# Delta rule scan: chunks of 64 tokens with a two-block forward substitution in place of chunks of 32, filter windows turned on TensorE, and a slot table for the order of the engines

### What is the reference?

```python
q, k, v = (silu(short_conv4(h @ W.T)) for each of Wq, Wk, Wv)
beta = sigmoid(h @ Wb.T)
# delta rule, chunk = 32
q, k = l2norm(q), l2norm(k); v, kb = v * beta, k * beta
A = where(tri, 0, -kb @ k.T)                    # of each chunk
for i in range(1, chunk): A[i, :i] += A[i, :] @ A[:, :i]
T = A + eye(chunk);  u = T @ v;  w = T @ kb
def step(S, (qi, ki, ui, wi)):
    attn = where(tri_s, 0, qi @ ki.T)
    u_i = ui - wi @ S
    o = qi @ S + attn @ u_i
    return S + ki.T @ u_i, o
delta = scan(step, 0, chunks)                   # 16 chunks one after another
short, longp = fir(v, 3 taps), fir(v, 63 taps)  # causal, one filter for each feature
gate_in = [h, mean and variance of short, longp, delta, v for each head]
probs = softmax((gelu(gate_in @ w1.T + b1) @ w2.T + base) / temp); floored, renormed
out = rmsnorm(sum_i probs_i * path_i) @ Wo.T;  x = x + ga * out
# then: layernorm, q, k, v of widths 128, 64, 32, 16 for the four quarters of the tokens, 8 heads, softmax attention
```

### Which lines change?

The scan's chunk becomes 64 tokens, so that there are 8 steps. The 32x32 inverses are made as before; the two blocks of a 64-token chunk are joined by a forward substitution on TensorE (first half, cross term, second half, and a transpose of w), four tiles each. k and v are turned to tokens on partitions by TensorE transposes instead of VectorE's, and a step's k^T u contracts over 64 tokens. The state becomes a block-diagonal 128x128 matrix, so w S and q S take one matmul each for all heads. The output of a tile comes with features on partitions and is turned by VectorE. The windows of the long filter no longer go through DRAM: v has 64 zero columns ahead of it, sixteen TensorE transposes make the windows, and four ScalarE copies take them out of PSUM. The table of lags is replaced by one that gives every stage of every tile, the scan's stages too, a slot number; each engine walks the slots in order. The rest of the diff gives names, PSUM banks and buffers that follow from this.

```diff
-VROWS = C * (NC - 1) + WIN
+PAST = WIN - C
...
-LAGS = dict(
-    delta_path=(1, 0, 0, 0),
-    delta_stats=(3, 1, 1, 2),
...
+    delta_stats=(111, 153, 220, 302),
...
+    take_v=(400, 438, 475, 555),
...
+    split1=(386, 433, 469, 548),
+    rest2=(395, 439, 475, 554),
+    stack=(480, 559),
+    take_stack=(494, 573),
+    take_stack_dve=(513, 592),
+    first_half=(5, 10, 55, 60),
+    take_first=(12, 17, 61, 66),
+    cross=(17, 22, 66, 71),
+    take_cross=(25, 29, 73, 78),
+    second_half=(30, 35, 77, 97),
+    take_solved=(36, 45, 84, 103),
+    turned=(47, 51, 89, 109),
+    take_turned=(51, 54, 92, 112),
+    scan_w=(-1, 82, 102, 126, 142, 172, 222, 271),
...
-WU_FIRST = 3
...
-        rr, wu = (t[:].rearrange("p (c k d) -> p c k d", k=2, d=C) for t in (RR, WU))
-        attnT, uC, S = sb("attnT", T), sb("uC", T), sb("S", T)
+        RR, RD, WU = sb("RR", NC * 2 * C), sb("RD", 2 * H * 2 * C), sb("WU", NT * 2 * D)
+        WH, gram, vN, TD, WT = sb("WH", 2 * H * 2 * C), sb("gram", T), sb("vN", T), kk, A
+        dN = vN
+        rr = RR[:].rearrange("p (c k d) -> p c k d", k=2, d=C)
+        wh, rd = (t[:].rearrange("p (t h k d) -> p t h k d", t=2, h=H, k=2) for t in (WH, RD))
+        wu = WU[:].rearrange("p (t k h d) -> p t k h d", t=NT, k=2, h=H)
+        attnT, S = sb("attnT", 2 * T), sb("S", 2 * D)
         tree = [sb(f"tree{i}", T) for i in range(2)]
...
-        v_dram = nc.dram_tensor("v_padded", (VROWS, D), F32, kind="Internal").ap()
...
-
-        wu_bank = lambda p: bank[4 + p % 2][:, 0:2 * 2 * C].rearrange("p (c k d) -> p c k d", c=2, k=2)
-        NP = NC // 2
-
-        out_bank = lambda t: bank[(6, 1)[t % 2]][:, 0:P]
-        wS = lambda c: bank[7][:, 2 * C * (c % 2):2 * C * (c % 2) + C]
-        ku = lambda c: bank[7][:, 4 * C + 2 * C * (c % 2):4 * C + 2 * C * (c % 2) + C]
...
-        def at_half(half, stages):
-
-            for t in reversed(range(NT)):
-                for name, stage in stages.items():
-                    if half == 2 * TC * (t + 1) + LAGS[name][t]:
-                        stage(t)
-
-
-        of_last = lambda stage: lambda t: stage(t) if t == NT - 1 else None
-        of_early = lambda stage: lambda t: stage(t) if t in TURNED[:-1] else None
-
+        long_chunk = lambda ap, t, p: ap[:, P * t + 2 * C * p:P * t + 2 * C * (p + 1)]
+
+        LC = 2 * C
+        NL = T // LC
+        WINDOW_BANKS = (4, 5, 6, 7)
+        by_head = lambda first_col, n, width: psum[:, 4:8, first_col:first_col + n * width].rearrange("p h (t i) -> p h t i", i=width)
+        of_head = lambda ap, width: ap.rearrange("p (t h i) -> p h t i", h=H, i=width)
+
+        out_bank = lambda t: bank[(7, 1)[t % 2]][:, 0:P]
+        wS, kU = bank[6][:, 0:D], bank[6][:, 2 * D:3 * D]
+
+        solve_bank = lambda t: bank[(5, 0)[t % 2]][:, 0:2 * D].rearrange("p (h k d) -> p h k d", h=H, k=2)
+        gram_bank = lambda t: bank[(5, 0)[t % 2]][:, 2 * D:4 * D].rearrange("p (h k d) -> p h k d", h=H, k=2)
+        wt_bank = lambda t: bank[(5, 0)[t % 2]][:, 2 * D:3 * D]
+
...
-
-                sp.wait_ge(s("v_chunked"), 1)
-                for h in range(H):
-                    sp.dma_start(v_dram[LONG - 1:LONG - 1 + T, DH * h:DH * h + DH].rearrange("(c i) d -> i c d", i=C),
-                                 cm(p_val[V])[heads[h]]).then_inc(s("v_stored"), 16)
-                sp.wait_ge(s("v_stored"), 16 * H)
-                sp.wait_ge(s("v_zeros_above"), 16)
-                sp.wait_ge(s("v_zeros_below"), 16)
-                sp.dma_start(win[0:WIN, :].rearrange("p (c d) -> p c d", d=D),
-                             bass.AP(v_dram.tensor, 0, [[D, WIN], [C * D, NC], [1, D]])).then_inc(s("win_loaded"), 16)
 
                 for t in range(TURNED[0]):
                     for r in range(3):
...
+                for t in range(NT):
+                    pe.wait_ge(s("h_ready"), t // 2 + 1)
+                    if t == 0:
+                        pe.wait_ge(s("modF_ready"), 1)
+                    m = pe.matmul(bank[0][:, P + H * t:P + H * t + H], tile(hT, t), second[:, SECOND["wbeta"]], start=True, stop=True)
+                m.then_inc(s("beta_made"), 1)
 
...
+                                m = pe.matmul(bank[4 + h][heads[q], C * t:C * t + C],
+                                              k_chunk[heads[h]], k_chunk[heads[h]], start=True, stop=True)
+                m.then_inc(s("kk_made"), 1)
+
+                pe.wait_ge(s("wtap2_ready"), 1)
+                convolve(2, bank[2]).then_inc(s("v_made"), 1)
+
+                pe.wait_ge(s("A_ready"), 1)
+                for t in range(NT):
+                    for p in range(2):
                         for h in range(H):
-                            m = pe.matmul(half_bank(6, n)[heads[h], C * c:C * c + C], k_chunk[heads[h]], k_chunk[heads[h]], start=True, stop=True)
-                    m.then_inc(s("kk_made"), 1)
-                pe.wait_ge(s("wtap2_ready"), 1)
-                convolve(2, bank[4]).then_inc(s("v_made"), 1)
+                            m = pe.matmul(bank[4 + h][LC * p:LC * p + LC, 2 * P + C * t:2 * P + C * t + C], long_chunk(kF, t, p)[heads[h]],
+                                          chunk(kF, TC * t + 2 * p + 1)[heads[h]], start=True, stop=True)
+                m.then_inc(s("gram_made"), 1)
                 pe.wait_ge(s("wtap0_ready"), 1)
                 pe.wait_ge(s("k_ready"), 2)
...
-                for c in range(NC):
-                    for h in range(H):
-                        m = pe.matmul(bank[7][heads[h], C * c:C * c + C], chunk(kF, c)[heads[h]], chunk(qF, c)[heads[h]], start=True, stop=True)
-                m.then_inc(s("kq_made"), 1)
-
+                pe.wait_ge(s("v_past_filled"), 1)
+                pe.wait_ge(s("v_ready"), 1)
+                pe.wait_ge(s("gram_ready"), 1)
+                for n, b in enumerate(WINDOW_BANKS):
+                    for c in range(4 * n, 4 * n + 4):
+                        m = pe.transpose(bank[b][0:WIN, D * (c % 4):D * (c % 4) + D], vPast[:, C * c:C * c + WIN], ident)
+                    m.then_inc(s("windows_turned"), 1)
+
+                for t in range(NT):
+                    m = pe.transpose(tile(bank[2], t), tile(vF, t), ident)
+                m.then_inc(s("v_turned"), 1)
...
                 busy(WARM[2], 1)
                 pe.wait_ge(s("toep_loaded"), 16)
-                pe.wait_ge(s("win_loaded"), 16)
+                pe.wait_ge(s("windows_taken"), len(WINDOW_BANKS))
                 for j in range(DH):
                     for h in range(H):
                         ch = DH * h + j
@@ -542,49 +572,80 @@
                                       win[0:WIN, ch:ch + D * (NC - 1) + 1:D], start=True, stop=True)
                 m.then_inc(s("long_made"), 1)
 
-
-                def make_wu(p, parts=range(4)):
-                    for n in parts:
-                        i, of_u = divmod(n, 2)
-                        c = 2 * p + i
-                        if p >= 2 and n == 0:
-                            pe.wait_ge(s("U_ready"), p - 1)
+                for t in range(NT):
+                    for p in range(2):
                         for h in range(H):
...
+                                          long_chunk(qF, t, p)[heads[h]], start=True, stop=True)
+                m.then_inc(s("kq_made"), 1)
+
+
...
+                def first_half(t):
+                    if t >= 2:
+                        pe.wait_ge(s("WT_ready"), t - 1)
+                    elif t == 1:
+                        pe.wait_ge(s("scaled_inverse"), 2)
+                    for p in range(2):
+                        rows = slice(LC * p, LC * p + C)
+                        for h in range(H):
+                            m = pe.matmul(solve_bank(t)[rows, h], chunk(TD, H * t + h)[rows], rr[rows, H * t + h], start=True, stop=True)
+                    m.then_inc(s("first_solved"), 1)
+
+                def cross(t):
+                    pe.wait_ge(s("first_taken"), t + 1)
+                    for p in range(2):
+                        rows, after = slice(LC * p, LC * p + C), slice(LC * p + C, LC * p + LC)
+                        for h in range(H):
+                            m = pe.matmul(gram_bank(t)[after, h], chunk(gram, H * t + h)[rows], wh[rows, t % 2, h], start=True, stop=True)
+                    m.then_inc(s("cross_made"), 1)
+
+                def second_half(t):
+                    pe.wait_ge(s("rest_ready"), t + 1)
+                    for p in range(2):
+                        after = slice(LC * p + C, LC * p + LC)
+                        for h in range(H):
+                            m = pe.matmul(solve_bank(t)[after, h], chunk(TD, H * t + h)[after], rd[after, t % 2, h], start=True, stop=True)
+                    m.then_inc(s("second_solved"), 1)
+
+                def turned(t):
+                    pe.wait_ge(s("U_ready"), t + 1)
+                    pe.transpose(wt_bank(t), wu[:, t, 0].rearrange("p h d -> p (h d)"), ident).then_inc(s("W_turned"), 1)
+
```

(232 more changed lines are left out.)

241 lines of the change are left out of this document (89 added, 152 removed).

### Where does the old version spend its time?

How to read it: one execution, slowest core, us unless ns; L and a number is a source line. 1 busy time by engine, 2 the same in 40 slices (tenths; PEclk the granted TensorE clock), 3 DMA queues, 4 the chain that set the end, 5 groups by cost and what they waited for, 6 DMA issues and landing times.

```text
span 136.3 us, 4138 instructions; the slowest of 8 cores (131.8 to 136.3 us)
## 1 busy us (share of the span) xinstructions
PE 103.0 (76%) x1715; PEld 74.2 (54%) x1716; DVE 86.2 (63%) x304; ACT 56.5 (41%) x135; POOL 43.6 (32%) x78
## 2 busy tenths in 40 slices
PE   6789999991355854865848984634697988999993
PEld 6767643690354743744635853523495776246772
DVE  0644999999994644188596678658697949112021
ACT  3354111960004524515732944752333231777340
POOL 4134300079988889999000000000037000000000
PEclk9999888888655555555555555555556666688888
DMA  4799987326000000000000112534000000000011
GB/s 126 199 233 305 226 228 225 49 81 149 5 5 5 5 2 5 7 0 5 0 7 0 38 42 48 131 81 98 0 0 2 5 0 0 0 0 5 0 38 38
DMA packets 11842, 8.16 MB, mean 60 GB/s; under 512 B 8432, under 2 KB 10960, under 8 KB 11600
## 3 DMA queue, kind: packets, MB, share of 16 engines
q1 hardware_dynamic: 11536, 7.48, 22.2%
q10 hardware_dynamic: 288, 0.43, 1.1%
HBM read 6.60 MB, written 1.34 MB: 58 GB/s over the span
## 4 chain that ended last, share of the span: by engine, by line
PE 44%; DVE 27%; DMA 12%; issue 9%; ACT 5%; SPq 2%; DVEq 0%
DMA early<-in_taps 5%; DMA shared<-v_padded 4%; PE psum L670 4%; PE psum L744 4%; DVE mx_tile L1348 3%; PE psum L597 3%; DMA v_padded<-paths 3%; PE psum L498 3%; PE psum L541 3%; PE psum L572 3%; PE psum L607 3%; PE psum L749 3%; PE psum L776 2%; DVE prod L1276 2%; PE psum L759 2%
## 5 line engine op out<-in xcount | busy, mean ns | idle before, releaser
L1097 POOL TENSOR_TENSOR base<-h,fourth 128x512 f32<-128x512 f32 x1 | 1.3, 1263 | 36.3 <-DVE h L1315 36.3
L468 PE MATMUL psum<-constants 128*128 128x128 f32 x62 | 10.9, 350 | 1.1 <-POOL constants L1015 1.1
L468 PEld LDWEIGHTS psum<-constants 128*128 128x128 f32 x62 | 10.4, 260 | 1.8 <-POOL constants L1015 1.1
L1348 DVE TENSOR_REDUCE mx_tile<-psum 128x2 f32<-128x512 f32 (+4 forms) x16 | 9.9, 648 | 1.9 <-PE psum L694 1.9
L997 ACT ACTIVATE shared<-psum 128x512 f32<-128x512 f32 (+1 forms) x16 | 8.1, 570 | 5.0 <-PE psum L744 3.0
L694 PE MATMUL psum<-early 96*128 96x128 bf16 (+3 forms) x41 | 7.3, 306 | 3.1 <-DVE mx_tile L1348 1.7
L541 PE MATMUL psum<-shared 96*32 96x16 f32 x256 | 3.7, 212 | 6.6 <-issue 3.6
L581 PE MATMUL psum<-uC,kC 32*32 32x32 f32 x120 | 5.2, 245 | 4.6 <-DVE uC L1216 3.2
L488 PE MATMUL psum<-hT,early 128*128 128x512 f32 (+3 forms) x16 | 8.7, 704 | 0.0
L358 ACT ACT_TABLE_LOAD x6 | 7.7, 1283 | 1.7 <-PEq L1523 1.7
L541 PEld LDWEIGHTS psum<-shared 96*32 96x32 f32 x256 | 3.4, 139 | 7.0 <-issue 7.0
(11 more groups left out here) (245 smaller groups left out, 280.9 us busy)
## 6 DMA issues: line engine op xcount, KB each, us to landing
shared<-in_toep SPq DMA_DIRECT2D x1, 1536.0 KB, 14.0
fourth<-in_fourth SPq DMA_DIRECT2D x1, 1098.0 KB, 16.5
early<-in_taps SPq DMA_DIRECT2D x3, 256.0 KB, 6.5
shared<-v_padded SPq DMA_DIRECT2D x1, 768.0 KB, 6.1
third<-in_third SPq DMA_DIRECT2D x1, 711.5 KB, 10.9
early<-qk_slots SPq DMA_DIRECT2D x3, 192.0 KB, 3.1
qk_slots<-parts SPq DMA_DIRECT2D x4, 96.0 KB, 2.3
second<-in_second ACTq DMA_DIRECT2D x1, 289.0 KB, 4.7
```

Source lines behind the costliest of these rows:

```text
L468: pe.matmul(bank[to][:, 3 * P:], constants[:, 0:P], constants[:, 0:P], start=True, stop=True)
L1348: dve.tensor_reduce(mx3[:, t - 1, ns[0]:ns[-1] + 1], bank[MAX_BANKS[i]][:, 0:keys * len(ns)].rearrange("p (m k) -> p m k", k=keys), AX, AL ...
```

### What were the times without the change?

| what | value |
|---|---|
| time, median of 3 | 136.98 us (136.41 to 139.23) |
| the profiled execution's own time | 138.11 us |
| span of its slowest core (4) | 136.3 us |
| spans of the 8 cores | 131.8 to 136.3 us |
| PE busy in the span | 103.0 us (76%), 1715 instructions |
| DVE busy | 86.2 us (63%), 304 instructions |
| ACT busy | 56.5 us (41%) |
| POOL busy | 43.6 us (32%) |

### What did the forecast say?

The prediction took the scan to be bound by sixteen VectorE-TensorE round trips and the order of stages between them. With 0 to 1 us gained ahead and 9 us in the scan, 137 less 9.5 gave 127.5 us, range 120 to 134.

### What happened to the run time?

The edit cost 9.8% of the run time.

The changed kernel takes 150.36 us (median, 150.08 to 150.79) against 137.32 us before: the ratio is 1.098, with a 95% interval of 1.091 to 1.105. It is 13 us slower; 127.5 us was forecast. The times are medians of all executions of a kernel, and the ratios leave out those in which the cores of a die ran in a slower state.

The account below looks back on a forecast made before the run.

Parts of the forecast that it names:

- The first step starts at about the same time, 0 to 1 us gained: Ahead of the scan: the DRAM trip goes, but VectorE's inverse still ends near 40 us; 0 to 1 us gained.
- four hops of substitution: Between VectorE's inverse and the first scan step: four dependent hops, namely first half, cross, second half, copy.
- The scan closes from 41.4 us to 32 or 33 us: First step to last delta path: closes toward VectorE's 27.0 us, stopped by gating in program order; 9 us gained.
- What lies behind it is the same work, 1 us more or less: The 29.2 and 22.9 us behind the scan: same work in similar order, perhaps 1 us more or less.
- The way to the slower side that the prediction named: Substitution and ScalarE copies interleave badly with gating, steps over twice as long, denser tail: about 140 us; slower 0.06.

### Why was the prediction wrong?

**The main cause.** The kernel became 13 us slower because TensorE's program ahead of the first scan step became the path. The first step starts at 58.5 us in place of 42.9 us (+15.6 us), though VectorE ends the inverse at the same time as before, 39.6 against 40.4 us. The start is made up so: the scaled inverse is ready at 41.2 us (0.8 us after the inverse of before), then waits 11.1 us until TensorE has done its earlier program, with the waits for ScalarE's copies in it, then 6.2 us of substitution follow; before, 2.5 us passed between the inverse and the first step. With four edits that shorten this program or its stalls (filler out, beta matmuls behind the k convolution, the substitution's loops exchanged, a 1.1 MB load issued later) the first state copy came 9.5 us sooner on the slowest core and the time fell by 10.1 us, from 150.36 to 140.25 us, about one for one. Of the 15.6 us, 8.5 us are the later start of the long filter and 7.1 us the longer way from there to the first step. The 8.9 us that the scan then gained were mostly given back by 7.3 us lost in the stretch behind it.

**"The first step starts at about the same time, 0 to 1 us gained": this is the step that failed.** The argument looked at the two waits that ended last before the change, VectorE's inverse and the DRAM trip, and added four hops of substitution. It had no term for TensorE's own queue, which before the change had stood idle for 3.04 us ahead of the filter, waiting for the trip's data. But the change put the work of the trip, of VectorE's transposes and of the substitution on that same queue. The parts:

- The filler had filled a DMA wait. Before the change it ended at 31.1 us, and the windows' data came at 34.1 us. With the wait gone its 3.45 us lay on the path; without it the kernel took 146.53 us, 3.8 us less.
- A stall of 3.2 us stands ahead of the q convolution, in which the engine waited for nothing that the profile shows, and the convolution behind it ran mostly at the lower of the two clock levels (granted clock 0.57, 6.4 us; the v convolution ahead of the stall, of the same shape, took 3.7 us at 1.00). With the 1.1 MB load issued later the stall was gone on five of eight cores, and the convolution took 3.69 us there; the time was 147.16 us, 3.2 us less, though the core that set it had kept its stall. So the loads and the stall hang together. The lower clock mostly comes with the stall, but not always: with the beta matmuls moved, two cores with stalls of 2.2 and 3.1 us kept the 3.69 us.
- Turning the windows and the values on TensorE and then waiting for ScalarE to copy them out of PSUM took 4.3 us of TensorE's time, from 32.07 to 36.35 us; before, nothing of this stood in its queue. The transposes were done at 34.4 us; ScalarE came to its copies only at 33.8 us, behind q's activation, a table load of 1.28 us and the norms of k.
- The substitution was counted as four short hops. For the two tiles it is six stages of 16 instructions at about 70 ns each. The four heads share the rows and columns of the array and start one behind the other, where before a group of eight instructions of half the width, its four heads in different rows and columns, started every 0.11 us. With the loops exchanged, so that neighbours lie in different rows and columns, an instruction took 57 ns, and the kernel 147.73 us, 2.6 us less.
- Two more stalls, of 1.98 us in the filter and 1.89 us in k^T q, stand behind the filler; before the change the filter had two, of 2.04 and 1.55 us. A wait of 1.22 us for ScalarE's copies of k^T q follows.

TensorE's timeline before the change, with the filler and two of those groups of eight:

```profile
27.69 3.38 PE L468 MATMUL psum<-constants 128*128 128x128 f32 x24
...
41.53 0.31 PE L554 MATMUL psum<-TI,RR 32*32 32x32 f32 x8
41.64 0.31 PE L554 MATMUL psum<-RR,TI 32*32 32x32 f32 x8
```

What the stalls are is inferred. The changed kernel's trace shows a queue for instructions (q8, 10 packets, 0.16 MB). On it one packet of 16 KB lands during each of the stalls of 3.20, 1.98 and 1.89 us, at 22.7, 44.8 and 48.5 us, and each stall ends 1.4 to 1.6 us later; on all eight cores it is 1.3 to 1.6 us. So they look like the fetching of instructions; no run tried this alone. The Trainium skill's page "Runtime: NRT & Kernel Launch", section "Instruction fetch mechanics", says that an engine's instructions are fetched in blocks over a DMA queue of its own and that the cost at a block's edge is mostly hidden. If the stalls are that fetch, it was not hidden here; the measurement decides.

**"The scan closes from 41.4 us to 32 or 33 us": right in its length, in part by luck.** It took 32.5 us. But the prediction let the stretch close toward VectorE's 27.0 us of work in it, and 6.1 us of that work were no longer there.

**"What lies behind it is the same work, 1 us more or less": wrong by 7.3 us in its first part.** From the last delta path to the turning of the maxima 36.5 us passed in place of 29.2. VectorE's busy time was 27.0 us in the scan and 21.8 us behind it before, and 20.9 and 28.3 us after: the shorter scan left some 6.5 us of the tiles' work behind itself. The maxima are not in it, they take 9.2 and 9.1 us there; what came over are the mixing, norms and splits of tiles (the third norm, for one, runs four times behind the scan in place of two). TensorE's busy time rose there from 20.0 to 27.6 us. So of the 8.9 us that the scan gained, 7.3 us were given back. With the four edits this stretch was again 36.4 us long, so these 7.3 us were still lost in the kernel that came within 1.019 of before. That the slot table's order is to blame, rather than the dependences, was not tried.

The way to the slower side that the prediction named, steps of over twice the length and a tail that gives the time back, was wrong in its first half: a step took 4.1 us on average (32.5 by 8) in place of 2.6 (41.4 by 16), 1.6 times as long. The second half came true in part, with the 7.3 us; the main loss came ahead of the scan.

### What carries over to other kernels?

When a change moves work from DMA or VectorE to TensorE, write down the receiving engine's whole program up to the point where the result is needed, with its filler and its stalls; an idle of 3 us on it is not room for 10 us of new work. A stage that gets shorter while other tiles' work is tied to it, by program order or by what it depends on, leaves that work behind: compare the busy time of the second engine before and after the stage, and not only the length of the stage.

### What did the runs show of the hardware?

VectorE's products with two SBUF inputs depended on GpSimd. The 128x1024 product took 2.10 us in the kernel before and 2.15 us with the four edits, GpSimd being busy in both, and 1.22 us in the changed kernel, where GpSimd was idle then; the 128x1024 sum, with one input, took 1.20 to 1.21 us in all three. With the four edits the cores differ in the same way: 1.22 us on the four on which GpSimd was idle when the product began, 2.15 to 2.30 us on the four on which it was busy. VectorE's and GpSimd's timelines of the slowest core with the four edits:

```profile
34.06 2.15 DVE L1245 TENSOR_TENSOR prod<-RS,early 128x1024 f32<-128x1024 f32 x1
...
36.73 1.21 DVE L1249 TENSOR_REDUCE Wt<-prod 128x64 f32<-128x1024 f32 x1
```

```profile
32.21 2.91 POOL L1109 TENSOR_TENSOR shF<-shF,sh 128x511 f32<-128x511 f32 x2
35.09 1.71 POOL L1123 TENSOR_TENSOR tree<-paths 128x256 f32<-128x256 f32 x1
```

and of the changed kernel:

```profile
31.34 1.22 DVE L1242 TENSOR_TENSOR prod<-RS,early 128x1024 f32<-128x1024 f32 x1
...
33.07 1.21 DVE L1246 TENSOR_REDUCE Wt<-prod 128x64 f32<-128x1024 f32 x1
```

```profile
36.44 1.05 POOL L1102 TENSOR_TENSOR RR<-vN,nr 128x512 f32<-128x512 f32 x1 [23.39 <-ACT vN L915]
```

This hid part of the loss: VectorE formed the matrix to be inverted at 18.5 us in place of 15.9, and still ended the inverse as early as before. With the four edits GpSimd's work came earlier and fell beside these products: on the slowest core the inverse ended at 43.65 us in place of 39.55, and TensorE had to wait for it. The Trainium skill's page "SBUF — State Buffer", section "SBUF: two separate sides", says that a VectorE instruction with two SBUF inputs and a GpSimd instruction exclude each other on a shared port pair; the trace agrees, with 0.9 us on this product and nothing on the sum.
